# q and k of a graph attention layer: ScalarE writes the rounded high half from PSUM, VectorE the low half from PSUM

## The edit

`qk_f` and GpSimd's two steps for q and k go. ScalarE's activation with the bias now writes the rounded high half straight into `qk_s`. VectorE's cast becomes the low half: two operations, each of 256 elements per partition, that read the bank once more, add the bias and subtract the high half. VectorE does them at the places in its list where the casts stood. Wherever TensorE waited for `qk_full` it now waits for `qk_lo`.

```diff
--- before.py
+++ after.py
@@ -128,7 +128,6 @@
         h1 = sb("h1", [P, C, D])
         h1t = sb("h1t", [P, K, N])
         h1t_s = sb("h1t_s", [P, 2, K, N], f32r)
-        qk_f = sb("qk_f", [P, 2, G * N])
         qk_s = sb("qk_s", [P, 2, 2, 2, G * N], f32r)
         qk_st = sb("qk_st", [P, 2, 2, J, G * N], f32r)
         v_sb = sb("v_sb", [P, 4, C, D])
@@ -173,7 +172,6 @@
         h1_ready, x1c_ready = sem("h1_ready"), sem("x1c_ready")
         h1t_mm, h1t_f, h1t_hi, h1t_lo = map(sem, ("h1t_mm", "h1t_f", "h1t_hi", "h1t_lo"))
         qk_proj = [sem("q_proj"), sem("k_proj")]
-        qk_full = [sem("q_full"), sem("k_full")]
         qk_hi = [sem("q_hi"), sem("k_hi")]
         qk_lo = [sem("q_lo"), sem("k_lo")]
         v_mm, v_ready = sem("v_mm"), sem("v_ready")
@@ -349,11 +347,6 @@
                 wait(pool, hi_ready, b.count(1, 1))
                 wait(pool, used, b.count(1, 0))
                 rest(parts[:, LO], full[:, :, :], parts[:, HI], done)
-
-            def qk_low_part(b, t):
-                wait(pool, qk_hi[t], b.count(1, 1))
-                r = b.slot(2)
-                rest(qk_s[:, r, t, LO, :], qk_f[:, t, :], qk_s[:, r, t, HI, :], qk_lo[t])
 
             def weight_low_part(m):
 
@@ -399,14 +392,10 @@
                     add_b0(b.plus(4))
                 if has(n, -1) and n != B:
                     low_part(b.plus(-1), attn_s, attn, attn_hi, out1_mm, attn_lo)
-                if has(n, 2):
-                    qk_low_part(b.plus(2), 0)
                 if has(n, 3):
                     factors(b.plus(3), 1, h1_ready)
                 if has(n, 4):
                     low_part(b.plus(4), h0_s, h0, h0_hi, yt_mm, h0_lo)
-                if has(n, 2):
-                    qk_low_part(b.plus(2), 1)
 
             fill()
             steps(pool, step)
@@ -461,19 +450,14 @@
                 nc.vector.tensor_tensor(parts[:, LO], full[:, :, :], parts[:, HI].bitcast(f32),
                                         ALU.subtract).then_inc(lo_ready, 1)
 
-            def qk_high_part(b, t):
-                r = b.slot(2)
-                wait(dve, qk_full[t], b.count(1, 1))
-                for j in range(J):
-                    wait(dve, stacked[r][j], b.turn(2, 64, 0))
-                nc.vector.tensor_copy(qk_s[:, r, t, HI, :], qk_f[:, t, :]).then_inc(qk_hi[t], 1)
-
-            def qk_split(b, t):
-                qk_high_part(b, t)
-                r = b.slot(2)
+            def qk_low_part(b, t, col, bank=1):
+
                 wait(dve, qk_hi[t], b.count(1, 1))
-                nc.vector.tensor_tensor(qk_s[:, r, t, LO, :], qk_f[:, t, :], qk_s[:, r, t, HI, :].bitcast(f32),
-                                        ALU.subtract).then_inc(qk_lo[t], 1)
+                for g in range(G):
+                    last = nc.vector.scalar_tensor_tensor(
+                        qk_s[:, b.slot(2), t, LO, N * g:N * (g + 1)], d_ps[bank][:, g, :], col[:, g:g + 1],
+                        qk_s[:, b.slot(2), t, HI, N * g:N * (g + 1)].bitcast(f32), ALU.add, ALU.subtract)
+                last.then_inc(qk_lo[t], 1)
 
             def stats(b, src, m):
 
@@ -564,8 +548,8 @@
                 split(first[0], h1t_s, h1t, h1t_f, v_mm, h1t_hi, h1t_lo)
                 stats_x1(first[1])
                 split(first[2], yt_s, yt, yt_f, out0_mm, yt_hi, yt_lo)
-                qk_split(first[0], 0)
-                qk_split(first[0], 1)
+                qk_low_part(first[0], 0, bqs, 1)
+                qk_low_part(first[0], 1, bk_col, 0)
                 stats_x(first[3])
                 graph_residual(first[2])
                 split(first[1], h1t_s, h1t, h1t_f, v_mm, h1t_hi, h1t_lo)
@@ -573,9 +557,9 @@
                 split(first[3], h0_s, h0, h0_f, yt_mm, h0_hi, h0_lo)
                 setup_far()
                 find_min(first[0], 0, 0)
-                qk_split(first[1], 0)
+                qk_low_part(first[1], 0, bqs, 0)
                 find_min(first[0], 0, 1)
-                qk_split(first[1], 1)
+                qk_low_part(first[1], 1, bk_col, 1)
 
             def step(b, n):
                 for h in range(H):
@@ -601,7 +585,7 @@
                         else:
                             high_part(b.plus(-1), attn_s, attn, attn_f, out1_mm, attn_hi)
                     if h == 5 and has(n, 2):
-                        qk_high_part(b.plus(2), 0)
+                        qk_low_part(b.plus(2), 0, bqs)
                     if h == 5 and has(n, 3):
                         graph_residual(b.plus(3))
                         stats_x1(b.plus(3))
@@ -610,7 +594,7 @@
                     if h == 6 and has(n, 4):
                         high_part(b.plus(4), h0_s, h0, h0_f, yt_mm, h0_hi)
                     if h == 7 and has(n, 2):
-                        qk_high_part(b.plus(2), 1)
+                        qk_low_part(b.plus(2), 1, bk_col)
                     if h == 7 and has(n, 0):
                         invert_sums(b)
                         move_probs(b, 7)
@@ -675,14 +659,15 @@
             def move_v(b, bank=0):
                 move(b, v_sb[:, b.slot(4), :, :], d_ps[bank], v_mm, x2_ready, v_ready, ring=4)
 
-            def qk_move(b, t, col, bank=1):
+            def qk_high_part(b, t, col, bank=1):
 
                 wait(act, qk_proj[t], b.count(1, 1))
-                wait(act, qk_lo[t], b.count(1, 0))
+                for j in range(J):
+                    wait(act, stacked[b.slot(2)][j], b.turn(2, 64, 0))
                 for g in range(G):
-                    last = nc.scalar.activation(qk_f[:, t, N * g:N * (g + 1)], d_ps[bank][:, g, :], ACT.Identity,
-                                                bias=col[:, g:g + 1])
-                last.then_inc(qk_full[t], 1)
+                    last = nc.scalar.activation(qk_s[:, b.slot(2), t, HI, N * g:N * (g + 1)], d_ps[bank][:, g, :],
+                                                ACT.Identity, bias=col[:, g:g + 1])
+                last.then_inc(qk_hi[t], 1)
 
             def exponentials(b, n, h):
 
@@ -719,15 +704,15 @@
                 move_h1t(first[0], 1)
                 move_yt(first[2], 0)
                 act.wait_ge(bqs_ready, 1)
-                qk_move(first[0], 0, bqs, 1)
-                qk_move(first[0], 1, bk_col, 0)
+                qk_high_part(first[0], 0, bqs, 1)
+                qk_high_part(first[0], 1, bk_col, 0)
                 norm_x1(first[1])
                 move_v(first[0], 1)
                 move_h1t(first[1], 1)
                 norm_x(first[3])
-                qk_move(first[1], 0, bqs, 0)
+                qk_high_part(first[1], 0, bqs, 0)
                 norm_x1(first[2])
-                qk_move(first[1], 1, bk_col, 1)
+                qk_high_part(first[1], 1, bk_col, 1)
                 exponentials(first[0], 0, 0)
                 move_v(first[1], 0)
 
@@ -747,11 +732,11 @@
                     if h == 3 and has(n, -1):
                         move(b.plus(-1), zt[:, :, :], d_ps[0], zt_mm, attn_f, zt_ready)
                     if h == 4 and has(n, 2):
-                        qk_move(b.plus(2), 0, bqs)
+                        qk_high_part(b.plus(2), 0, bqs)
                     if h == 5 and has(n, 4):
                         norm_x(b.plus(4))
                     if h == 6 and has(n, 2):
-                        qk_move(b.plus(2), 1, bk_col)
+                        qk_high_part(b.plus(2), 1, bk_col)
                     if h == 6 and has(n, 0):
                         move_probs(b, 5)
                     if h == 7 and has(n, 3):
@@ -912,10 +897,10 @@
                 pe.wait_ge(yt_f, 3)
                 pe.wait_ge(w_ready, 2)
                 project_qk(first[0], 1, wk_s, 0)
-                pe.wait_ge(qk_full[0], 1)
+                pe.wait_ge(qk_lo[0], 1)
                 pe.wait_ge(w_ready, 4)
                 project_v(first[0], 1)
-                pe.wait_ge(qk_full[1], 1)
+                pe.wait_ge(qk_lo[1], 1)
                 graph_product(first[2], 0)
                 pe.wait_ge(v_ready, 1)
                 transpose_h1(first[1], 1)
@@ -925,7 +910,7 @@
                 pe.wait_ge(h1t_f, 2)
                 project_qk(first[1], 1, wk_s, 1)
                 scores(first[0], 0, 1)
-                pe.wait_ge(qk_full[0], 2)
+                pe.wait_ge(qk_lo[0], 2)
                 project_v(first[1], 0)
 
             def step(b, n):
@@ -947,7 +932,7 @@
                         if has(n, -2):
                             wait(pe, x2_ready, b.count(1, -1))
                         else:
-                            wait(pe, qk_full[1], b.count(1, 2))
+                            wait(pe, qk_lo[1], b.count(1, 2))
                         aggregate(b.plus(3))
                     if h == 2 and has(n, -1):
 
@@ -974,7 +959,7 @@
                             wait(pe, h1t_f, b.count(1, 3))
                         graph_product(b.plus(3))
                     if h == 5 and has(n, 2):
-                        wait(pe, qk_full[0], b.count(1, 3))
+                        wait(pe, qk_lo[0], b.count(1, 3))
```

(2 more changed lines are left out.)

## The program it belongs to

```python
h = jnp.maximum(_layernorm(x), 0.0)
x = x + jnp.einsum('bnd,do->bno', jnp.einsum('nm,bmd->bnd', adj, h), weight) + bias
h = jnp.maximum(_layernorm(x), 0.0)
q = (h @ Wq + bq).reshape(b, n, H, HD)
k = (h @ Wk + bk).reshape(b, n, H, HD)
v = (h @ Wv + bv).reshape(b, n, H, HD)
scores = jnp.einsum('bqhd,bkhd->bhqk', q, k) / jnp.sqrt(HD)
scores = scores + (1.0 - adj)[None, None] * -1000000000.0
attn = jax.nn.softmax(scores, axis=-1)
out = jnp.einsum('bhqk,bkhd->bqhd', attn, v).reshape(b, n, d)
x = x + out @ Wo + bo
```

## The kernel as it stood

| | before |
|---|---|
| time, median of 3 runs | 606.15 us (604.88 to 607.98) |
| span of the profiled execution | 605.0 us |
| TensorE matmul busy | 567.2 us (94%) |
| VectorE busy | 521.4 us (86%) |
| ScalarE busy | 494.1 us (82%) |
| GpSimd busy | 430.4 us (71%) |
| mean granted TensorE clock | 0.985 |
| chain that ended last, share on TensorE | 88% |

### Profiler output for the unedited kernel

The page is one execution under the profiler, slowest core; times in us unless marked ns, Lnnn a source line. Parts: engine busy times, 40 slices in busy tenths (PEclk is TensorE's granted clock), DMA queues, the critical chain, the costliest instruction groups (busy, mean ns, idle before and its releaser), DMA issues.

```text
span 605.0 us, 18238 instructions
## 1 busy us (share of the span) xinstructions
PE 567.2 (94%) x5128; PEld 512.3 (85%) x5128; DVE 521.4 (86%) x1752; ACT 494.1 (82%) x1545; POOL 430.4 (71%) x544
## 2 busy tenths in 40 slices
PE   3789999999989998999989999899999999999985
PEld 2678899999979997999989999799988999998863
DVE  5798999999789997799979999799977999988884
ACT  4368898888888987788978888788877898888882
POOL 4856878877867877677877777688776787875311
PEclk9889999999999999999999999999998999999998
DMA  7066665565566555377654557755555665555660
GB/s 208 2 140 157 159 156 135 145 162 147 148 160 164 141 148 146 98 174 174 150 139 118 146 145 172 174 118 147 144 146 141 158 148 145 136 142 132 151 161 36
DMA packets 52940, 86.38 MB, mean 143 GB/s; under 512 B 10256, under 2 KB 11792, under 8 KB 52880
## 3 DMA queue, kind: packets, MB, share of 16 engines
q1 hardware_dynamic: 52736, 85.50, 57.7%
q10 hardware_dynamic: 144, 0.26, 0.1%
HBM read 10.23 MB, written 8.39 MB: 31 GB/s over the span
## 4 chain that ended last, share of the span: by engine, by line
PE 88%; DVE 4%; ACT 3%; issue 3%; DMA 1%; POOL 0%; DVEq 0%; ACTq 0%; POOLq 0%
PE d_ps L787 44%; PE pt_ps L853 18%; PE s_ps L841 11%; PE o_ps L877 11%; PE d_ps L862 2%; ACT probs L696 2%; PE d_ps L813 2%; DVE s_ps L524 1%; DMA xt<-in_x_dram 1%; DVE qk_s L475 0%; DVE h1t_s L461 0%; DVE nmax L524 0%; ACT h L653 0%; DVE x L513 0%; ACT qk_f L683 0%
## 5 line engine op out<-in xcount | busy, mean ns | idle before, releaser
L696 ACT ACTIVATE probs<-s_ps,nmax 128x256 f32<-128x256 f32 x512 | 239.3, 478 | 64.5 <-DVE nmax L524 63.9
L524 DVE CUSTOM_DVE_ANT_0 s_ps<-s_ps,far 128x256 f32<-128x256 f32 x512 | 206.4, 447 | 45.9 <-PE s_ps L841 34.4
L853 PE MATMUL pt_ps<-ident,probs 128*128 128x128 f32 x1024 | 155.1, 274 | 15.2 <-ACT probs L696 13.2
L853 PEld LDWEIGHTS pt_ps<-ident,probs 128*128 128x128 f32 x1024 | 117.7, 140 | 19.8 <-issue 11.6
L841 PE MATMUL s_ps<-qk_st 128*128 128x256 f32 x512 | 113.4, 303 | 0.4 <-ACT probs L696 0.4
L696 ACT ACTIVATION_READ_ACCUMULATOR probs<-s_ps,nmax 128x1 f32 x512 | 106.2, 207 | 0.0
L841 PEld LDWEIGHTS s_ps<-qk_st 128*128 128x128 f32 x512 | 78.7, 191 | 26.0 <-issue 15.7
L307 POOL TENSOR_TENSOR qk_s<-qk_f,qk_s 128x512 fp32r<-128x512 f32 x60 | 77.0, 1284 | 27.0 <-DVE qk_s L469 27.0
L533 DVE COPY probs_t<-pt_ps 128x512 f32<-128x512 f32 x128 | 85.6, 668 | 3.6 <-PE pt_ps L853 3.6
L706 ACT ACTIVATE probs_t<-pt_ps 128x512 f32<-128x512 f32 x128 | 78.6, 614 | 4.9 <-PE pt_ps L853 1.5
L307 POOL TENSOR_TENSOR attn_s<-attn,attn_s 128x512 fp32r<-128x512 f32 x31 | 40.1, 1292 | 45.1 <-DVE attn_s L455 45.1
(11 more groups left out here) (76 smaller groups left out, 1056.9 us busy)
## 6 DMA issues: line engine op xcount, KB each, us to landing
qk_st<-qk_s SPq DMA_DIRECT2D x512, 128.0 KB, 2.4
xt<-in_x_dram SPq DMA_DIRECT2D x32, 256.0 KB, 3.1
out_dram<-x SPq DMA_DIRECT2D x32, 256.0 KB, 2.3
adj_nat<-in_adj_dram ACTq DMA_DIRECT2D x1, 256.0 KB, 3.8
w_in<-in_L_gnn_weight_dram SPq DMA_DIRECT2D x1, 256.0 KB, 3.8
w_in<-in_L_gnn_Wq_dram SPq DMA_DIRECT2D x1, 256.0 KB, 6.0
w_in<-in_L_gnn_Wk_dram SPq DMA_DIRECT2D x1, 256.0 KB, 6.7
w_in<-in_L_gnn_Wv_dram SPq DMA_DIRECT2D x1, 256.0 KB, 6.6
```

Source lines behind the costliest of these rows:

```text
L524: last = nc.vector.tensor_tensor_reduce(bank[:, c, :], bank[:, c, :], far[:, c, :], 1.0, BIG, ALU.add, ALU.min, nmax[:, b.slot(2), h, c:c ...
L696: last = nc.scalar.activation(probs[:, h % 4, c, :], s_ps[h % S_BANKS][:, c, :], ACT.Exp, bias=nmax[:, b.slot(2), h, c:c + 1], scale=-1.0, ...
L853: last = nc.tensor.transpose(pt_ps[h % 2][:, d, P * c:P * (c + 1)], probs[:, h % 4, c, P * d:P * (d + 1)], ident[:, :])
```

## Timing with the edit

Change in run time: +14.2%.

| | changed kernel |
|---|---|
| time, median of 4 runs | 692.94 us (691.31 to 695.97) |
| kernel before beside it, median of 4 runs | 607.07 us |
| ratio | 1.142, 95% interval 1.138 to 1.146 |
| span of the profiled execution | 694.2 us |

The account below looks back on a forecast made before the run. TensorE was taken to bound the kernel. To the kernel before, 59 stalls of 1.3 to 1.4 us add 77 to 83 us, and the pipeline fill gets back some 2 us: 684 us, range 667 to 703.

Parts of the forecast that it names:

- TensorE sets the end: Whole kernel: TensorE is busy 94% of the span; GpSimd's removed step and VectorE's removed casts are off the path.
- VectorE can't run ahead: Heads 5 and 7: VectorE reaches the low part only after the minimum search of scores TensorE issued just before the transposes.
- Two operations of 256 elements from PSUM: VectorE's low part at head 5: about 0.75 us together, so the bank is free near 337.65.
- Each of 59 stalls: TensorE before the k projection (head 5) and output product (head 7): 1.3 to 1.4 us each, 77 to 83 us.
- The fill: Pipeline fill: gets back some 2 us, since VectorE does less there.
- The rival: VectorE runs ahead, delays fall into TensorE's existing waits: 603 us; chance 0.03 for faster by over 0.5%.

## Afterwards

### Why the time rose: the forecast, step by step

**The main cause: TensorE now waits for VectorE before it may write the PSUM bank again, and VectorE serves that wait only behind a minimum search which itself waits for TensorE's scores.** The changed kernel took 692.94 us against 607.07 us. Moving only that wait in the old kernel, from ScalarE's copy to VectorE's cast, took 697.3 us. Giving the release back to ScalarE in the changed kernel took 605.09 us.

- *TensorE sets the end, and the work taken from GpSimd and VectorE is off the path.* Right for what went. GpSimd's 78.4 us less shortened nothing: with its step gone and the bank freed by ScalarE the kernel took 605.09 us, 0.4% under before. What VectorE took over is not free, though. In that variant its low part took 1.21 us where the cast took 0.69 us, the residual behind it came later, and the aggregation product that waits for the residual started some 0.3 us late, so that a plain step was 0.33 us longer.
- *VectorE can't run ahead, since the search waits for scores that TensorE has just issued.* Right. VectorE stands idle 0.24 us for the scores, searches, and writes the low part. TensorE starts 0.04 us after that. With the low part put ahead of the search the kernel took 634.27 us, and TensorE's wait fell from 86.4 to 20.3 us.
- *Two operations of 256 elements from PSUM take about 0.75 us together.* Too little by 0.12 us: 0.79 us from the start of the pair to the start of the next operation, but 0.87 us to its end, which is what TensorE waits for.
- *Each of 59 stalls, two in a step, costs 1.3 to 1.4 us.* The count is right, the size was too small. The idle time is 1.42 us, and each stall also takes away an overlap: before, the k projection started at 336.16 while the transposes ahead of it ran until 336.40, and behind a stall it can't. On the chain that ended last the two products so count 1.69 and 1.65 us instead of 1.43 and 1.40 us, though each lasts as long as before. A plain step is 3.35 us longer, and each stall costs 1.67 us. The forecast measured the delay from 336.40, where the chain's piece begins, and not from 336.16, where the product began. By 3.35 us a step, 29 intervals between k projections would have grown by 97 us instead of the 77 to 83 us of the forecast.
- *What was not foreseen, and hid that error.* Before, five steps in which the four-step loop turned were 2.1 to 3.7 us longer than the others, 14.0 us in all; in the changed kernel none is. The 29 intervals between the k projections of the steps grew by 82.5 us (511.4 to 594.0). The forecast of 684 us, range 667 to 703, holds the measured time by luck in part, because the two misses work against each other: had the turns cost 14.0 us again, the changed kernel would have come to some 707 us (an estimate, 692.94 + 14.0).
- *The fill, ahead of the first step, gets back some 2 us.* Not seen: the first k projection in the steps starts at 55.92 us instead of 53.02 us, 1.7 us of which is its own stall. The rest of the 89.2 us between the two spans is the drain, 44.3 us instead of 40.6 us behind the last k projection, with a stall of its own.
- *The rival, that the delays fall into waits that TensorE has anyway.* A plain step before had no wait of TensorE to hide them in: it was busy 17.23 of 17.23 us. Only the turns of the loop had one, 14.0 us in all, and in the changed kernel they cost nothing. That the stalls hid them is not shown: with the wait alone moved the stalls were nearly as long (1.21 and 1.09 us), and the turns cost 18.2 us.

### What to carry to other kernels

When a step goes from one engine to another, look at who frees which buffer, and at what stands ahead of that step in the new engine's list: an engine with 14% idle time still holds up a full one if its release stands behind an operation that waits for the full engine's newest result. Count in such a stall the search, the step and the way back, and then the overlap that the first product behind the stall loses (0.24 us here). Here a plain copy that frees the bank gave back the whole loss (605.09 us), and the releasing step put ahead of the operation that waits gave back 59 of 86 us (634.27 us).

### What the runs showed of the hardware

**Pauses where a loop turns.** In the kernel before VectorE pauses at the turn, between the residual and the next search, for 2.1 to 2.2 us at four of the five turns, and the trace names nothing that released it. In the changed kernel ScalarE pauses at the turn instead, 1.9 to 2.0 us at five turns, while all steps stay alike. Their rows (timeline, one turn of each):

```profile
237.13 0.43 DVE L524 CUSTOM_DVE_ANT_0 s_ps<-s_ps,far 128x256 f32<-128x256 f32 x1 [2.10 <-issue]
```

```profile
185.98 0.47 ACT L681 ACTIVATE probs<-s_ps,nmax 128x256 f32<-128x256 f32 x1 [1.92 <-issue]
```

In the kernel before TensorE then waited 1.87 us for the exponentials at that turn. Its granted clock was 1.00 (2.4 GHz) up to 239, near the end of that wait, and then, on average, 0.58 from 239 to 241 and 0.71 from 241 to 244, between that level and 1.2 GHz; over the step it was 0.92, and the step was 3.68 us longer. In the turning step that starts at 155.86 TensorE waited 1.91 us, the clock stayed at 1.00, and the step was 2.13 us longer. Why the clock fell in one and not in the other stays open. The Trainium skill, "Runtime: NRT & Kernel Launch", section "Instruction fetch mechanics", says that a taken branch to a page out of the window makes the engine wait for a fetch; pauses with no releaser at the loop's turn agree with it. Why they moved from VectorE to ScalarE stays open; no run here isolated it. With the wait alone moved neither engine shows such a pause, and yet five turning steps were 2.7 to 4.3 us longer.

**GpSimd holds up a cast of VectorE.** The cast of `h1t` from SBUF to SBUF took 1.20 us in the kernel before, where GpSimd's addition ran until 329.39, and 0.42 us in the changed kernel, where that addition had ended (first VectorE, then GpSimd, of before; then the cast of after):

```profile
328.48 1.20 DVE L455 CAST h1t_s<-h1t 128x512 fp32r<-128x512 f32 x1
```

```profile
328.08 1.31 POOL L336 TENSOR_TENSOR x1c<-x,c_bc 128x512 f32<-128x512 f32 x1
```

```profile
311.83 0.42 DVE L444 CAST h1t_s<-h1t 128x512 fp32r<-128x512 f32 x1
```

The medians over the steps are 1192 and 421 ns. The Trainium skill, "SBUF — State Buffer", section "SBUF: two separate sides", calls the port pair that GpSimd shares with certain VectorE operations an exclusive lock, which the one that starts first holds for the whole instruction; the traces agree, since the slow cast ends 0.3 us after GpSimd's addition. In the steps of neither kernel does TensorE show a wait for this operand, so the faster cast gave the changed kernel nothing that the trace shows.
